# State-space projections go to the banks of the decays, in the middle of a slot, with one buffer per convolution block

## The diff under test

The projected blocks go to LO, HI and GATE in place of INTER and GATE, dt and the sums of the decays go to INTER in place of LO and HI. In the second slot the projections of dt and of blocks 0 and 1 (`project_bc`, `project_x(ahead, 0, ...)`) come ahead of `prepare`, that of block 2 behind the spans; in the third slot the sums of the decays and blocks 3 and 4 come ahead of `prepare`. The waits move accordingly. `raw` is one tile with a place for every block; the convolution works in `x_act` itself (block 0 in `bc`), and ScalarE copies block 0 to its places in `bc_act` (`place_bc`). The halos of all blocks are copied in one operation each way. Convolutions, activations and tanhs stand at other places of the slots.

```diff
-        raw = [sb(f"raw{i}", [P, 4, TAPS - 1 + P]) for i in range(3)]
-        pre = [sb(f"pre{i}", [P, 4, P]) for i in range(3)]
+        raw = sb("raw", [P, CHUNKS, QUAD, TAPS - 1 + P])
+        bc = sb("bc", [P, QUAD, P])
+        def block_of(a, o):
+            return bc[:, :, :] if o == 0 else x_act[a.q][:, o - 1, :, :]
...
@@ TensorE, slots
-                    if k == 0:
-                        pe.wait_ge(S["chunk_in"], a.chunks(CHUNKS - 1))
-                        if begun:
-                            pe.wait_ge(S["y1_ready"], a.slots(-1))
-                    elif a.i == 0:
-                        pe.wait_ge(S["y1_ready"], a.slots(-1))
-                    elif a.i == 1:
+                    if a.i == 1:
                         pe.wait_ge(S["hT_ready"], ahead.steps())
                     elif a.i == 2:
-                        pe.wait_ge(S["chunk_in"], ahead.chunks(2))
-                    else:
-                        pe.wait_ge(S["chunk_in"], ahead.chunks(4))
+                        pe.wait_ge(S["dt_raw_ready"], ahead.steps())
+                    elif a.i == 3:
+                        pe.wait_ge(S["factors_ready"], ahead.steps())
+                    elif drain:
+                        pe.wait_ge(S["y1_ready"], a.slots(-1))
                     from_state(a)
                     from_chunk(a)
                     if drain:
                         project_out(before)
+                    pe.wait_ge(S["span_ready"], a.slots())
+                    if a.i == 1:
+                        inter_bank_free(a)
+                        project_dt(ahead, INTER)
+                        project_bc(ahead, LO)
+                        project_x(ahead, 0, HI)
+                    elif a.i == 2:
+                        inter_bank_free(a)
+                        sum_decays(ahead)
+                        project_x(ahead, 2, HI)
+                        project_x(ahead, 3, LO)
...
                     prepare(to_come, drain)
-                    pe.wait_ge(S["span_ready"], a.slots())
-                    if a.i == 2:
-                        pe.wait_ge(S["dt_raw_ready"], ahead.steps())
-                    if a.i == 3:
-                        pe.wait_ge(S["factors_ready"], ahead.steps())
+                    if a.i == 1:
+                        pe.wait_ge(S["chunk_in"], ahead.chunks(1))
+                    elif a.i == 2:
+                        pe.wait_ge(S["chunk_in"], ahead.chunks(4))
                     span_of(to_come)
...
                     elif a.i == 1:
-                        inter_bank_free(a)
-                        project_bc(ahead)
-                        gate_bank_free(a)
-                        project_x(ahead, 0, GATE)
-                        pe.wait_ge(S["span_ready"], a.slots(1))
-                        project_dt(ahead, 0)
-                        pe.wait_ge(S["chunk_in"], ahead.chunks(0))
-                        project_x(ahead, 1, INTER)
-                        project_dt(ahead, 1)
-                    elif a.i == 2:
-                        gate_bank_free(a)
-                        project_x(ahead, 2, GATE)
-                        inter_bank_free(a)
-                        project_x(ahead, 3, INTER)
-                        pe.wait_ge(S["span_ready"], a.slots(1))
-                        sum_decays(ahead)
+                        gate_bank_free(a)
+                        project_x(ahead, 1, GATE)
                     to_state(a)
...
@@ ScalarE, slots
+                    if a.i == 3:
+                        tanh_chunk(ahead, 4)
                     copy_yT(before)
                     scale_h(before)
-                    if a.i == 3:
-                        tanh_chunk(ahead, 4)
+                    if a.i == 1:
+                        dt_logs(ahead)
+                        take_in(ahead, 0, LO)
+                        take_in(ahead, 1, HI)
+                    elif a.i == 2:
+                        place_bc(ahead)
+                        decay_factors(ahead)
+                        tanh_chunk(ahead, 2)
+                        take_in(ahead, 3, HI)
+                        take_in(ahead, 4, LO)
                     tanh_z(to_come)
                     copy_x(to_come)
+                    if a.i == 1:
+                        tanh_chunk(ahead, 0)
                     square(a)
+                    if a.i == 2:
+                        tanh_chunk(ahead, 3)
                     spans(to_come)
                     if a.i == 0:
                         copy_hT(ahead)
                     elif a.i == 1:
-                        take_in(ahead, 0, INTER)
-                        take_in(ahead, 1, GATE)
-                        dt_logs(ahead)
-                        take_in(ahead, 2, INTER)
-                        tanh_chunk(ahead, 0)
                         tanh_chunk(ahead, 1)
-                    elif a.i == 2:
-                        take_in(ahead, 3, GATE)
-                        take_in(ahead, 4, INTER)
-                        tanh_chunk(ahead, 2)
-                        tanh_chunk(ahead, 3)
-                        decay_factors(ahead)
+                        take_in(ahead, 2, GATE)
...
@@ ScalarE, new
+            def place_bc(a):
+                act.wait_ge(S["chunk_act"], a.chunks(0))
+                for m in range(2):
+                    for e in range(2):
+                        of, to = (slice(NST * n, NST * (n + 1)) for n in (m, e))
+                        ins = nc.scalar.copy(bc_act[a.q][to, m, :, :], bc[of, e::2, :])
+                ins.then_inc(S["bc_placed"], 1)
...
@@ VectorE, slots
+                    if a.i == 2:
+                        activate(ahead, 0)
+                        activate(ahead, 1)
                     decay_inter(a)
-                    if a.i == 3:
-                        convolve(ahead, 4)
-                        activate(ahead, 2)
+                    if a.i == 2:
+                        convolve(ahead, 2)
+                    elif a.i == 3:
                         activate(ahead, 3)
+                        activate(ahead, 4)
                     finish(a)
...
-                    if a.i == 3:
-                        activate(ahead, 4)
+                    if a.i == 1:
+                        dt_in(ahead)
+                        if a.j >= 2:
+                            write_h(...)
+                        convolve(ahead, 0)
+                        dt_out(ahead)
+                    elif a.i == 2:
+                        activate(ahead, 2)
+                        convolve(ahead, 3)
                     gate_z(to_come)
                     times_dt(to_come)
+                    mask(to_come)
+                    if a.i == 1:
+                        convolve(ahead, 1)
+                    elif a.i == 2:
+                        convolve(ahead, 4)
                     weigh(to_come)
...
-                    if a.i == 1:
-                        convolve(ahead, 0)
-                        dt_in(ahead)
-                        convolve(ahead, 1)
-                        dt_out(ahead)
-                        if a.j >= 2:
-                            normalise(...)
-                    elif a.i == 2:
-                        activate(ahead, 0)
-                        activate(ahead, 1)
-                        convolve(ahead, 2)
-                        convolve(ahead, 3)
-                        if a.j >= 2:
-                            write_h(...)
+                    if a.i == 0 and a.j >= 2:
+                        normalise(...)
```

More of the change, by code:

```diff
@@ L133, in mamba_layers @@
         hT = two("hT", [P, KC, QUAD, P])
-        halo = [[sb(f"halo{l}_{q}", [P, CHUNKS, 4, TAPS - 1]) for q in range(QUADS)] for l in range(LAYERS)]
+        halo = [[sb(f"halo{l}_{q}", [P, CHUNKS, QUAD, TAPS - 1]) for q in range(QUADS)] for l in range(LAYERS)]
         state = [[sb(f"state{l}_{q}", [P, 2, DIN]) for q in range(QUADS)] for l in range(LAYERS)]
-        raw = [sb(f"raw{i}", [P, 4, TAPS - 1 + P]) for i in range(3)]
-        pre = [sb(f"pre{i}", [P, 4, P]) for i in range(3)]
-        tanh = two("tanh", [P, 4, P])
+        raw = sb("raw", [P, CHUNKS, QUAD, TAPS - 1 + P])
+        bc = sb("bc", [P, QUAD, P])
+        tanh = two("tanh", [P, QUAD, P])
         x_act = two("x_act", [P, XM, QUAD, P])
@@ L168, in mamba_layers @@
             dt_proj dt_raw_ready dt_low_ready dt_exp_ready dt_log_ready dt_pos_ready dt_ready dt_a_ready a_ready cum_done factors_ready
-            chunk_proj chunk_in halo_in halo_out conv1 conv2 conv3 chunk_tanh chunk_act
+            chunk_proj chunk_in bc_placed halo_in halo_out conv1 conv2 conv3 chunk_tanh chunk_act
             z_done x_turned cb_done span_done z_tanh_ready z_gated x_copied b_copied span_ready skip_ready xdt_ready xend_ready rise_ready
@@ L235, in turn_h, with project_dt, project_bc @@
                 mm.then_inc(S["h_turned"], 1)
-            def project_dt(a, e):
-                for i in (2 * e, 2 * e + 1):
+            def project_dt(a, to):
+                for i in range(QUAD):
```

(166 more changed lines are left out.)

## What the kernel has to compute

```python
def _mamba2_block(h, wi, cw, cb, dtb, a_log, d_skip, nw, wo):    # twice
    zxbcdt = einsum('blc,pc->blp', h, wi)
    z, xBC = zxbcdt[..., :512], zxbcdt[..., 512:1152]
    dt = softplus(zxbcdt[..., -8:] + dtb)
    xBC = silu(depthwise_causal_conv(xBC, cw, taps=4) + cb)
    xs, Bm, Cm = xBC[..., :512], xBC[..., 512:576], xBC[..., 576:]
    dA = exp(dt * -exp(a_log))
    # scan over positions, 8 heads of 64 channels, 64 states
    s = s * dA_t + (dt_t * x_t) outer B_t
    y = einsum('bhps,bs->bhp', s, C_t)
    ...
    y = (y + d_skip * xs) * silu(z)
    y = y * rsqrt(mean(y * y) + EPS) * nw
    return einsum('bld,cd->blc', y, wo)
```

## The kernel as it stood

| | |
|---|---|
| median of 3 runs | 5337.19 us (5323.93 to 5349.36) |
| the profiled execution | 5324.07 us, span 5322.2 us |
| PE busy | 4281.9 us, 80% |
| DVE busy | 3063.8 us, 58% |
| ACT busy | 1353.4 us, 25% |
| POOL busy | 1913.6 us, 36% |
| 800 to 1400 us (state-space stage) | PE 548.83, DVE 366.46, ACT 245.09, POOL 272.81 us of 600; granted clock 0.89 |

### One profiled run, no edit

One profiled execution on the slowest core, in us unless ns is written; L12 is line 12 of the kernel. 1 busy time (PEld: TensorE's weight loads), 2 busy tenths in 40 slices (PEclk: granted clock), 3 DMA queues, 4 the chain that ended last, 5 costly groups with the idle time before them and its releaser, 6 DMA issues. The chain is left out here.

```text
span 5322.2 us, 53952 instructions
## 1 busy us (share of the span) xinstructions
PE 4281.9 (80%) x16373; PEld 2693.5 (51%) x16373; DVE 3063.8 (58%) x4684; ACT 1353.4 (25%) x2497; POOL 1913.6 (36%) x1646
## 2 busy tenths in 40 slices
PE   6999999989898989889987822210888849999999
PEld 3555555555555555546655622210444426666666
DVE  5666665666666566654554489998777741122222
ACT  3444443444343434312222200000000002222222
POOL 3444444444444444400000058871878710000000
PEclk8989888988898989889997755555888869999999
DMA  2000000000000000011110010001000110000000
GB/s 91 1 1 1 1 1 2 1 1 1 1 1 1 1 1 1 1 39 44 36 30 5 0 63 16 0 4 6 6 6 6 6 33 8 8 8 12 8 8 12
DMA packets 72627, 62.40 MB, mean 12 GB/s; under 512 B 32214, under 2 KB 66330, under 8 KB 71962
## 3 DMA queue, kind: packets, MB, share of 16 engines
q1 hardware_dynamic: 61082, 56.44, 3.6%
q0 software_dynamic: 11264, 2.91, 1.0%
HBM read 49.88 MB, written 9.44 MB: 11 GB/s over the span
## 5 line engine op out<-in xcount | busy, mean ns | idle before, releaser
L1913 PE MATMUL se_b<-se_spread,se_is_lane 128*128 128x512 f32 (+1 forms) x1056 | 469.0, 584 | 112.5 <-DVE se_spread L1836 112.5
L2201 DVE SCALAR_TENSOR_TENSOR m_z<-m_by,m_gate_in,m_z 128x256 f32<-128x256 f32 x256 | 123.9, 484 | 672.9 <-PE m_by L2113 672.9
L2104 PE MATMUL m_bh<-m_tokT,gs_w 128*128 128x512 f32 x1024 | 453.7, 596 | 0.0
L2113 PE MATMUL m_by<-gs_w,m_hid 128*128 128x256 f32 x2048 | 452.5, 379 | 0.0
L724 DVE SCALAR_TENSOR_TENSOR pre<-raw,cw,pre 128x512 f32<-128x512 f32 x495 | 419.1, 853 | 46.3 <-POOL raw L580 34.6
L2113 PEld LDWEIGHTS m_by<-gs_w,m_hid 128*128 128x128 f32 x2048 | 386.6, 190 | 65.3 <-issue 15.3
L600 POOL TENSOR_TENSOR x_skip<-x_tok,d_half 128x512 f32<-128x512 f32 x129 | 164.2, 1273 | 662.2 <-ACT x_tok L500 662.2
L315 PEld LDWEIGHTS bank<-x_dt,mix 128*128 128x128 f32 x2048 | 310.5, 239 | 107.7 <-issue 107.7
L1913 PEld LDWEIGHTS se_b<-se_spread,se_is_lane 128*128 128x128 f32 x1056 | 205.1, 209 | 307.5 <-issue 307.5
L306 PE MATMUL bank<-w_out,yT 128*128 128x256 f32 x1024 | 350.3, 502 | 8.2 <-ACT yT L482 8.2
L315 PE MATMUL bank<-x_dt,mix 128*128 128x64 f32 x2048 | 331.1, 329 | 1.5 <-issue 1.5
(11 more groups left out here) (331 smaller groups left out, 7909.5 us busy)
## 6 DMA issues: line engine op xcount, KB each, us to landing
m_w<-in_W SPq DMA_DIRECT2D x32, 512.0 KB, 4.1
X<-in_x SPq DMA_DIRECT2D x8, 1024.0 KB, 11.1
out<-X SPq DMA_DIRECT2D x16, 512.0 KB
gs_edge<-in_edges SPq DMA_DIRECT2D x1, 4096.0 KB
te_b_word<-in_edges SPq DMA_DIRECT2D x1, 4096.0 KB, 22.3
gs_w<-in_W SPq DMA_DIRECT2D x8, 512.0 KB
se_src_row<-gs_src_rows,se_src_at POOLq DMA_INDIRECT x176
se_dst_row<-gs_dst_rows,se_dst_at POOLq DMA_INDIRECT x176
```

Of the source, the lines that this page charges most:

```text
L1913: mm = nc.tensor.matmul(bank[i][:, 0:w], is_lane[u][:, c, :], row[:, o:o + w], start=False, stop=False, skip_group_check=True)
L2104: mm = nc.tensor.matmul(bank_h[g % 2][:, :], w1[:, e, k, m * P:(m + 1) * P], tokT[:, k, :], start=(k == 0), stop=(k == KC - 1))
L2113: mm = nc.tensor.matmul(bank_y[y % 4][:, :], hid[e % 2][:, m, i * P:(i + 1) * P], w2[:, e, m, :], start=(m == 0), stop=(m == FM - 1))
```

## Measured

New time over old: 0.9588, so faster.

| | before | after |
|---|---|---|
| median | 5330.56 us (4 runs, 5297.29 to 5349.36) | 5108.81 us (4 runs, 5100.84 to 5112.18) |
| profiled execution | 5324.07 us, span 5322.2 us | 5100.84 us, span 5099.0 us |

The ratio is 0.9588, 95% interval 0.9538 to 0.9639: 221.75 us, or 6.9 us for each of the 32 steps.

The account below looks back on a forecast made before the run. TensorE was taken to set the pace in the state-space stage: 5337 us, less 283 us of stops and slow products, plus 64 us given back, about 5118 us; range 5045 to 5220 us, faster by over 0.5%: 0.89.

Parts of the forecast that it names:

- That the stops and the slow products behind them go: Ahead of the product with the state: two stops a step, 4.0 us, and slow products behind them, 4.9 us, would go.
- Which part of the change does it: Projections into LO and HI in mid-slot, emptied by ScalarE during TensorE's other work, would remove the stops; no separate size given.
- What the old kernel loses: TensorE, state-space stage: 4.0 us in holes plus 4.9 us behind them, 8.9 us a step, about 283 us over 32 steps.
- What is given back: VectorE's third slot: three convolutions, 6.8 us, delay the weighing that releases the next mix; 2 us a step, 64 us.
- That ScalarE reaches blocks 1 and 4 too late, and the span products wait in mid-slot: Middle of both slots: with VectorE's crowding, three stops at 4.4 us replace two, 141 us more, 5478 us; slower: 0.06.

## Afterwards

### Why the prediction held, and which terms of its sum did not

The main cause of the 222 us is that TensorE, the engine that sets the pace, no longer stops ahead of the product with the state. The old kernel did so twice in each step, for 2.0 us each time (67.3 us in 34 waits in a stretch of 1200 us), and mostly ran the following products at about half speed; the changed kernel has no such wait, and its mean step is 61.5 us instead of 68.2 us, 32 x 6.7 = 214 us.

*That the stops and the slow products behind them go* was predicted. It held for both stops, and for the products of the third slot, which now take 1.97 and 1.95 us. In the fourth slot a new stop has come, with slow products behind it. The granted clock in the middle of the stage rose from 0.89 to 0.95.

*Which part of the change does it.* The prediction gave this to the projections into the decays' banks. This step failed: no run with those banks has the two stops, but the banks are not needed for that, and not enough for the gain. The old kernel with a buffer per block alone took 5291.21 us (0.9930 of before): one stop was made by the ring of three buffers. With the logarithms of dt moved behind the taking in of block 2 as well it took 5198.16 us (0.9752), and both stops were gone with the old banks. In the changed kernel the rest, down to 0.9588, hangs on VectorE's and ScalarE's work coming earlier and spread out. With the changed kernel's banks and early projections, but the taps, activations and tanhs at their old places, the kernel took 5430.75 us, 2.1% more than the old one: TensorE then waited twice a step for ScalarE, 4.8 us in the mean. So the early projections paid only together with the spread of the taps; that the spread in turn needs them is argued, not shown. The five raw buffers are not what the new order needs: with a ring of three put back the changed kernel took 5112.73 us. The old banks were tried with two orders of ScalarE's tanhs (5198.16 and 5262.18 us). Whether a better order could reach the changed kernel's time with them was not tried.

*What the old kernel loses.* The prediction said 8.9 us a step, 283 us in all. This term was too small. An estimate of a step without stops adds up slots that run nearly undisturbed: the medians of the first two in the changed kernel, 11.7 and 17.9 us, the quicker half of its third slots, 15.2 us, and about 11.1 us for the fourth, which is 12.04 us less 0.91 us of gaps, the median with VectorE's weighing put ahead of its last convolution. So a step needs about 55.9 us, and the old one took 68.2 us: 12.3 us, or some 394 us. Left out were the wait of the turns of x for the last activation (with other gaps 1.9 us in the mean fourth slot) and the other products at half speed.

*What is given back.* The prediction put 2 us a step, 64 us, on the convolutions that crowd the third slot of VectorE and hold back the weighing. The place was right: in the changed kernel TensorE waits 2.1 us in the mean fourth slot for the mix. The size was too small again. The nine tap operations, put at 6.8 us, took 8.3 to 9.2 us. And the products behind this gap run slow like those behind the old ones, for which the 2 us left no room: the product with the mix takes 3.2 us in the mean and not 2.0, that with w_out 3.4 and not 1.95 (granted clock 0.53 over the 6.8 us behind one such gap). The step stands at 61.5 us against 55.9, 5.6 us or some 179 us, of which 4.8 us lie in the fourth slot. With the weighing put ahead of the last convolution the kernel took 5024.64 us, 84 us less.

By this estimate two terms of the sum were each more than 110 us short, in opposite directions, and the difference forecast, 219 us, came out beside the 222 measured. The predicted 5118 us owes its closeness to that, which is luck.

*That ScalarE reaches blocks 1 and 4 too late, and the span products wait in mid-slot* was named as the way to a slower kernel, at three stops of 4.4 us a step. It happened only at its edge: 4.5 us in 5 waits in 1200 us, 0.9 us the longest.

### What to carry to other kernels

A short stop of TensorE cost more than its length here when the clock fell behind it, so price a new stop like an old one, with the slow products, also where the change itself makes it. Where a step is pipelined over engines that work in order, look at the stages behind an early stage that you move forward: here the move paid only with them (5108.81 us, against 5430.75 us with them left in place). Taking one wait away showed the next one three times. Sum the loss from whole slots against an undisturbed slot, not from the waits and two operations.

### What the runs showed of the hardware

The taps took longer where they overlapped GpSimd's work. Of the kernel after, the timeline: the three taps of block 0 with GpSimd idle, those of block 1 with GpSimd at work, and two small GpSimd operations beside the latter.

```profile
1010.69 2.33 DVE L736 SCALAR_TENSOR_TENSOR bc<-raw,cw,bc 128x512 f32<-128x512 f32 x3 [1.77 <-ACT bc L453]
...
1015.15 3.03 DVE L736 SCALAR_TENSOR_TENSOR x_act<-raw,cw,x_act 128x512 f32<-128x512 f32 x3
...
1016.82 0.62 POOL L604 TENSOR_SCALAR r<-ssq 128x1 f32<-128x1 f32 x1
...
1017.52 1.07 POOL L606 TENSOR_TENSOR r<-r,minus_half 128x1 f32<-128x1 f32 x1
```

In the kernel before, those two small operations took 0.19 and 0.55 us at the median of 71 each. Spread over the slots, the taps meet GpSimd more often: in the stretch from 400 to 1600 us one took 854 ns in the mean before and 932 ns after, 752 ns for block 0 and 975 ns for the others. The Trainium skill, page "SBUF — State Buffer", section "Who interferes with whom", says that a VectorE instruction with two SBUF inputs contends with a GpSimd instruction that reads SBUF, that the port pair the two share is an exclusive lock, and that issue order decides who blocks. By that rule the taps, which read two SBUF tiles, would be such instructions, and the rows agree: 2.33 against 3.03 us. No run here took GpSimd's work away to price it in the whole.

Most stops of TensorE of 1.6 to 2.5 us had products at about half speed behind them. In the old kernel's third slots, behind 2.0 us, the product with w_out took 2.9 to 3.73 us in 30 of 32 steps and 1.97 us in two; in the changed kernel's fourth slots, behind 1.6 to 2.5 us, it took 2.9 to 3.73 us in 30 of 31 steps. Gaps of 0.2 us left it at 1.95 us in every third slot of the changed kernel. A long stop just ahead is not the only way to slow products: with the weighing put ahead of the last convolution, one fourth slot had them behind gaps of 0.54 and 0.22 us.

```profile
528.67 0.63 PE L302 MATMUL bank<-ident,y 128*128 128x128 f32 x4 [0.54 <-issue]
...
530.57 2.84 PE L319 MATMUL bank<-x_dt,mix 128*128 128x64 f32 x16 [0.22 <-issue]
533.20 3.73 PE L310 MATMUL bank<-w_out,yT 128*128 128x256 f32 x8
```

The granted clock was 0.61 from 530.57 to 539.30 us. Why it fell there stays open.
